# Four 64x64 TensorE tiles for the values, the per-block weights and the low product, and a forward stage with a scaled transform matrix

**Trace summary.** How to read it: one execution, slowest core, us unless ns; L and a number is a source line. 1 busy time by engine, 2 the same in 40 slices (tenths; PEclk the granted TensorE clock), 3 DMA queues, 4 the chain that set the end, 5 groups by cost and what they waited for, 6 DMA issues and landing times. The chain is left out here.

```text
span 4184.4 us, 136748 instructions
## 1 busy us (share of the span) xinstructions
PE 3819.5 (91%) x61200; PEld 2415.1 (58%) x61200; DVE 2733.4 (65%) x3200; ACT 2378.6 (57%) x3721; POOL 1594.7 (38%) x1125
## 2 busy tenths in 40 slices
PE   4797768999999999999999999999999999789998
PEld 1343336666666666666666666666666666433333
DVE  5655534767676777676767666767676676556666
ACT  2454435666666666666666666666666666423232
POOL 0000001455555555555555554545455545500000
PEclk9898887999999999999999999999999999899999
DMA  6665532222322232232222223232323222199999
GB/s 249 241 270 213 198 136 47 43 58 58 70 48 58 58 68 61 48 68 60 58 55 61 63 55 68 55 64 48 66 50 70 58 58 58 32 362 404 404 404 364
DMA packets 738104, 513.35 MB, mean 123 GB/s; under 512 B 610464, under 2 KB 612640, under 8 KB 727328
## 3 DMA queue, kind: packets, MB, share of 16 engines
q1 hardware_dynamic: 694048, 370.88, 32.2%
q10 hardware_dynamic: 34816, 67.12, 4.2%
q0 software_dynamic: 8704, 67.11, 3.9%
HBM read 303.19 MB, written 201.85 MB: 121 GB/s over the span
## 5 line engine op out<-in xcount | busy, mean ns | idle before, releaser
L700 DVE SCALAR_TENSOR_TENSOR psum<-m_h,m_tap_w,psum 128x1024 f32<-128x1024 f32 x1024 | 1320.2, 1289 | 33.8
L497 POOL TENSOR_TENSOR m_hi<-m_hi,m_xc 128x1024 f32<-128x1024 f32 x128 | 303.2, 2369 | 698.3 <-ACT m_hi L549 698.3
L503 POOL TENSOR_TENSOR m_sq<-m_qk 128x512 f32<-128x512 f32 x256 | 266.6, 1041 | 715.4 <-ACT m_qk L579 715.4
L1052 PE MATMUL psum<-i_z_sb,i_idct_h 128*128 128x512 f32 x1024 | 457.2, 600 | 55.8 <-DMA i_z_sb<-z_dram 55.8
L275 PE MATMUL psum<-f_xn,f_dct_h 128*128 128x512 f32 x1024 | 449.7, 602 | 12.8 <-ACT f_xn L235 12.8
L835 PEld LDWEIGHTS psum<-m_wqk,m_xd 64*128 64x128 f32 x4096 | 257.7, 190 | 235.8 <-ACT m_qk L579 163.5
L579 ACT ACTIVATE m_qk<-psum 128x512 f32<-128x512 f32 x512 | 309.2, 604 | 141.9 <-PE psum L835 141.9
L835 PE MATMUL psum<-m_wqk,m_xd 64*128 64x128 f32 x4096 | 304.3, 287 | 84.6 <-ACT m_qk L579 68.0
L1052 PEld LDWEIGHTS psum<-i_z_sb,i_idct_h 128*128 128x128 f32 x1024 | 190.5, 191 | 322.5 <-issue 320.5
L814 PE MATMUL psum<-m_dct_w,m_y_st 128*128 128x128 f32 x2560 | 336.6, 283 | 34.5 <-DMA m_y_st<-y_dram 34.5
L1087 ACT ACTIVATE i_x_sb<-i_x_sb,offset,gain 128x1024 f32<-128x1024 f32 x128 | 151.8, 1232 | 360.1 <-DMA i_x_sb<-x 360.1
(11 more groups left out here) (87 smaller groups left out, 6030.8 us busy)
## 6 DMA issues: line engine op xcount, KB each, us to landing
m_y_st<-y_dram SPq DMA_DIRECT2D x256, 320.0 KB, 5.6
f_x_sb<-x POOLq DMA_DIRECT2D x32, 2048.0 KB, 15.3
y_dram<-f_y_sb SPq DMA_DIRECT2D x64, 1024.0 KB, 6.9
z_dram<-m_out SPq DMA_DIRECT2D x256, 256.0 KB, 4.0
i_z_sb<-z_dram SPq DMA_DIRECT2D x256, 256.0 KB, 10.7
i_x_sb<-x SPq DMA_DIRECT2D x128, 512.0 KB, 12.2
result<-i_o_sb ACTq DMA_DIRECT2D x128, 512.0 KB, 7.5
m_coef<-coef SPq DMA_DIRECT2D x32, 512.0 KB, 6.5
```

Of the source, the lines that this page charges most:

```text
L497: nc.gpsimd.tensor_tensor(part, part, xc[:, rows], ALU.add).then_inc(u_done, 1)
L700: nc.vector.scalar_tensor_tensor(out=conv_acc, in0=rows, scalar=tap_w[:, t:t + 1], in1=conv_acc, op0=ALU.mult, op1=ALU.add).then_inc(tap_s ...
L1052: last = nc.tensor.matmul(psum[:, 2 * (n % 4) + q, :], idct_h[:, k, m * P:(m + 1) * P], z_sb[:, slot, k, q, :], start=(k == 0), stop=(k == 1))
```

**Timings so far.**

| | before |
|---|---|
| median of three runs | 4194.82 us |
| profiled execution | 4186.1 us |
| its span | 4184.4 us |
| TensorE busy | 3819.5 us (91%) |
| VectorE busy | 2733.4 us (65%) |
| ScalarE busy | 2378.6 us (57%) |
| GpSimd busy | 1594.7 us (38%) |

**Task.**

```python
x = x + ref(group_norm(x, 32 groups))            # x: (4, 256, 256, 64) f32, NHWC
# inside ref, MH, MW: 256x256 cosine matrices, K = 8, heads = 4, dim_head = 16
x_dct = einsum('bchw,kw->bchk', x_in, MW); x_dct = einsum('bchw,kh->bckw', x_dct, MH)
x_tri = 8x8 blocks of x_dct                      # (bs, 32*32, 64 positions, 64 channels)
q = l2norm(split(x_tri @ Wq)); k = l2norm(split(x_tri @ Wk)); v = split(x_tri @ Wv)
attn = softmax(einsum('bnhdm,bnhem->bnhde', q, k) * rescale, axis=-1)   # 16x16 per head and block
x2 = (attn @ v, heads joined) @ proj_w + proj_b  # x_low
h1 = gelu(conv1x1(x_dct, c1a)); h1 = gelu(depthwise3x3(h1, c1b))
x_conv = h1 + x_dct; x_high = gelu(conv1x1(x_conv, c2)) + x_conv
x_out = coef * x_low + (1 - coef) * x_high + x_dct
x_out = inverse cosine transform over w, then over h
```

**Patch.** Forward stage: ScalarE no longer normalises the input. The cosine matrix is multiplied by the reciprocal deviation of each row instead, once a batch; TensorE reads the loaded input as it is, and the mean comes back as a bias for each output row, in the addition on VectorE. The input buffer is a ring of nine parts of 1024 columns (before: four quarters of 2048 columns); stores hold 512 columns instead of 1024. The loops are unrolled.

Mix stage: the probabilities are spread over 64 columns (four heads) instead of 32 (two), so that the per-block weights are products on 64x64 tiles, half as many as before on 32x32. Values are eight products on 64x64 tiles instead of four with a block-diagonal 128x128 matrix. The two halves of the channels and the two halves of the blocks use the four tiles in turn, in the low product too, where before only the two tiles on the diagonal were used. The order of the period is changed.

```diff
-                        normalise(0)
-                        for t in range(1, TILES):
-                            normalise(t)
-                            keep_left(t - 1)
-                        keep_left(TILES - 1)
+                    for k in range(2):
+                        nc.scalar.activation(dct_s[:, b % 2, k, :], dct_h[:, k, :], ACT.Identity, scale=rstd[:, k:k + 1]
+                                             ).then_inc(scaled, 1)
...
-                                        last = nc.tensor.matmul(psum[:, bank, :], dct_h[:, k, m * P:(m + 1) * P],
-                                                                xn[:, t % 2, g, k, :], start=(k == 0), stop=(k == 1))
+                                    last = nc.tensor.matmul(psum[:, bank, :], dct_s[:, b % 2, k, m * P:(m + 1) * P],
+                                                            x_sb[:, n % F_SLOTS, k, g, cols],
+                                                            start=(k == 0), stop=(k == 1))
...
+                for n in range(B * PARTS):
+                    add_sides(n)
+                    if n + PARTS < B * PARTS:
+                        row_stats(n + PARTS)
+                    if n % PARTS == PARTS - 1 and n + 1 < B * PARTS:
+                        group_stats(n // PARTS + 1)
...
-                    nc.vector.tensor_tensor(probs[:], logits[:].unsqueeze(2).to_broadcast([P, NB, 2, DH]),
-                                            side_inv[:].unsqueeze(3).to_broadcast([P, NB, 2, DH]), ALU.mult
+                    nc.vector.tensor_tensor(probs[:], logits[:].unsqueeze(2).to_broadcast([P, NB, HEADS, DH]),
+                                            side_inv[:].unsqueeze(3).to_broadcast([P, NB, HEADS, DH]), ALU.mult
...
-                def low(n):
+                def low(n, pair):
...
+                    for m in range(8):
+                        for wide_half in range(2):
+                            spot = 2 * pair + wide_half
+                            r = slice(64 * wide_half, 64 * wide_half + 64)
+                            bank = psum[:, LOW_BANKS[LOW_ORDER[spot]], :].rearrange("p (r w) -> p r w", r=K)
+                            for h in range(2):
+                                last = nc.tensor.matmul(bank[64 * h:64 * h + 64, :, 8 * m:8 * m + 8],
+                                                        rw[par(n, 2)][r, h, 8 * pair + m, :],
+                                                        v[par(n, 2)][r, h, 8 * pair + m, :], start=True, stop=True)
...
-                    nc.tensor.matmul(ring_tile(n, "v", j), v_w,
-                                     xd[par(n, 0)][:, 8 * j:8 * j + 8].rearrange("p w k -> p (w k)"),
-                                     start=True, stop=True).then_inc(ring_full, 1)
+                    for wide_half in range(2):
+                        blocks = slice(16 * wide_half + 8 * part, 16 * wide_half + 8 * part + 8)
+                        for h in range(2):
+                            r = slice(64 * h, 64 * h + 64)
+                            last = nc.tensor.matmul(banks[h][64 * wide_half:64 * wide_half + 64, :], v_w[r, r],
+                                                    xd[par(n, 0)][r, blocks].rearrange("p w k -> p (w k)"),
+                                                    start=True, stop=True)
...
-                        for g in range(4):
-                            r = slice(32 * g, 32 * g + 32)
-                            last = nc.tensor.matmul(bank[r, m * C:(m + 1) * C],
-                                                    probs[r, 8 * j + m].rearrange("p s e -> p (s e)"), wp[r, :],
-                                                    start=True, stop=True)
+                        for wide_half in range(2):
+                            nb = 16 * wide_half + 8 * part + m
                             blk = nb % 2 * T2 + nb // 2
                             for h in range(2):
                                 r = slice(64 * h, 64 * h + 64)
+                                last = nc.tensor.matmul(banks[h][64 * wide_half:64 * wide_half + 64, m * C:(m + 1) * C],
+                                                        probs[r, blk].rearrange("p s e -> p (s e)"), wp[r, :],
+                                                        start=True, stop=True)
...
                 def period(n):
-                    dct(n, 0)
-                    dct(n, 1)
+                    for j in range(5):
+                        dct(n, j)
                     project(n, 0)
-                    dct(n, 2)
-                    dct(n, 3)
+                    c1(n, 0)
+                    c1(n, 1)
                     project(n, 1)
-                    dct(n, 4)
-                    c1(n, 0)
-                    project(n, 2)
-                    c1(n, 1)
                     c1(n, 2)
-                    project(n, 3)
                     c1(n, 3)
                     c1(n, 4)
...
-                    score(n, 0)
+                    score(n, 1)
                     inverse(n, 0)
-                    score(n, 1)
+                    score(n, 2)
                     inverse(n, 1)
-                    score(n, 2)
+                    score(n, 3)
                     inverse(n, 2)
                     k_norms(n)
-                    score(n, 3)
                     inverse(n, 3)
                     c2(n, 0, 1)
                     c2(n, 1, 1)
-                    low(n)
-                    for j in range(4):
-                        values(n, j)
+                    low(n, 0)
+                    values(n, 0)
+                    low(n, 1)
+                    values(n, 1)
```

More of the change, by code:

```diff
@@ L32 @@
 COLS = HW * C
[L33 to L38, removed]
+PART = 1024
+PARTS = COLS // PART
+PART_TILES = PART // BANK
+F_TILES = COLS // BANK
+F_SLOTS, Y_SLOTS, LEFT_KEPT = PARTS + 1, 3, 4
 LEFT_BANKS, RIGHT_BANKS = 2, 4
@@ L61 @@
 NORM_BANK, S_BANK, CONV_BANK = 3, 4, 6
+LOW_ORDER = (0, 2, 1, 3)
 LOW_BANKS = (3, 4, 5, 3)
@@ L91, in forward_phase @@
         rstd = sb("rstd", [P, 2])
-        shift = sb("shift", [P, 2])
+        row_bias = sb("row_bias", [P, 2, 2])
         consts_loaded = sem("consts_loaded")
-        x_loaded = [sem(f"x_loaded{q}") for q in range(QUARTERS)]
+        x_loaded = [sem(f"x_loaded{i}") for i in range(F_SLOTS)]
         zeroed = sem("zeroed")
         stats_done = sem("stats_done")
+        aggregated = sem("aggregated")
         group_mm = sem("group_mm")
@@ L100, in forward_phase @@
         std_done = sem("std_done")
-        xn_ready = sem("xn_ready")
+        rstd_ready = sem("rstd_ready")
+        scaled = sem("scaled")
+        bias_full = sem("bias_full")
+        bias_ready = sem("bias_ready")
         left_full = sem("left_full")
-        left_ready = sem("left_ready")
+        left_kept = sem("left_kept")
         right_full = sem("right_full")
         right_used = sem("right_used")
-        y_stored = [sem(f"y_stored{i}") for i in range(2)]
+        y_stored = [sem(f"y_stored{i}") for i in range(Y_SLOTS)]
         pad_stored = sem("pad_stored")
@@ L120, in _ @@
                                      ).then_inc(pad_stored, 16)
[L121 to L130, removed]
+                for t in range(B * F_TILES):
+                    b, col = t // F_TILES, t % F_TILES * BANK
+                    sp.wait_ge(right_used, 2 * t + 2)
+                    for m in range(2):
+                        sp.dma_start(y_rows[b, 1 + m * P:1 + (m + 1) * P, :, col:col + BANK],
+                                     y_sb[:, t % Y_SLOTS, m]).then_inc(y_stored[t % Y_SLOTS], 16)
                 sp.wait_ge(pad_stored, 2 * B * 16)
-                for slot in range(2):
-                    sp.wait_ge(y_stored[slot], B * QUARTERS * 32 + 1)
+                for slot in range(Y_SLOTS):
+                    sp.wait_ge(y_stored[slot], len(range(slot, B * F_TILES, Y_SLOTS)) * 32)
             @block.gpsimd
             def _(pool):
[L137 to L143, removed]
+                for n in range(B * PARTS):
+                    b, col = n // PARTS, n % PARTS * PART
+                    wait(pool, right_full, (n - F_SLOTS + 1) * 2 * PART_TILES)
+                    for k in range(2):
+                        pool.dma_start(x_sb[:, n % F_SLOTS, k], x_view[b, :, k, :, col:col + PART]
+                                       ).then_inc(x_loaded[n % F_SLOTS], 16)
             @block.vector
@@ L148, in _ @@
                 nc.vector.memset(eps[:], 1e-5).then_inc(zeroed, 1)
[L149 to L154, removed]
@@ L156, in row_stats @@
-                def row_stats(b, q):
-                    dve.wait_ge(x_loaded[q], b * 32 + 32)
+                def row_stats(n):
+                    dve.wait_ge(x_loaded[n % F_SLOTS], n // F_SLOTS * 32 + 32)
                     for k in range(2):
                         for g in range(2):
[L161 to L164, removed]
+                            for t in range(PART_TILES):
+                                spot = g * (COLS // BANK) + n % PARTS * PART_TILES + t
```

(88 more changed lines are left out.)

160 lines of the change are left out of this document (66 added, 94 removed), and 2 rows, old and new, of the table RING.

**Predicted.** The prediction took TensorE to bound the mix and forward stages: 4195 us less 200 in the mix stage and 40 in the forward stage, inverse stage unchanged, gave 3955 us, with a range of 3810 to 4075 us.

**Effect.** Run time stayed within half a per cent, down by 0.28%.

| | before | after |
|---|---|---|
| median | 4185.19 us (16 runs) | 4173.83 us (16 runs) |
| profiled execution's span | 4184.4 us | 4171.1 us |
| TensorE busy | 3819.5 us (91%) | 3597.1 us (86%) |
| VectorE busy | 2733.4 us (65%) | 2816.4 us (68%) |
| ScalarE busy | 2378.6 us (57%) | 2181.2 us (52%) |

The ratio of after to before is 0.9972, with a 95% interval of 0.996 to 0.9985: faster by 0.3%, where 5.7% was forecast (3955 against 4195 us).

A forecast was written before the change was run, and what follows sets the result against it.

The forecast's parts named there:

- The rate of the four tiles: Mix stage: time per record on four 64x64 tiles, deciding between 330 us and 135 us saved in all; about 200 expected.
- the faster of the two rates: Mix stage: four 64x64 tiles really run together at about 17 to 20 ns a record, saving 5 us a period, 330 in all.
- The second rate: Mix stage: loading 64 columns of weights limits products to 34 ns a record, saving 2.1 us a period, 135 us.
- Whatever shortens TensorE there shortens the span until another engine's chain takes over: Mix stage: TensorE, busy 973 of 1000 us, is the bound, so cutting its work cuts the time; about 200 us expected.
- Less what the ring and the later probabilities give back: Mix stage: a deduction for the ring and probabilities twice as wide on VectorE, leaving about 200 us; no separate size given.
- The prediction's other side: Mix stage: four dense tiles lower the clock to about 0.90, adding some 230 us; near 4250 us; slower by over 0.5%: 0.04.
- The forward stage: At three batch boundaries, smaller parts and a spare slot cut TensorE's standing still by about 13 us each: 40 us.

**Why the prediction was wrong.**

The main cause of the measured outcome: in the mix stage TensorE has about 5.5 us a period less to do at full clock (38.1 against 43.6 us, counted record by record), but it stands still for 4.0 us more (5.4 against 1.4) and loses 2.0 us more to the lowered clock (3.0 against 1.0). The period is 46.5 us where it was 46.0. (By the stage's mean clock alone it would be 6.3 us less work and 2.8 us more of clock.) The kernel is faster by 0.3% only because of the forward stage: with the new forward stage and the old mix stage it took 4138.35 us, with both new 4173.83 us.

**The rate of the four tiles: the faster of the two rates came.** The prediction gave two rates, 17 to 20 ns a record with 5 us saved a period, or one limited by weight loads with 2.1 us saved, and took the middle. The per-block weights and the low product run at 18 ns a record (1.16 us for 64), the values' groups of eight at 1.09 to 1.14 us. At full clock these three kinds of groups take 6.9 us a period where they took 12.1: 5.2 us saved. The second rate, read from the norms' 34 ns a record, did not hold for these tiles. (Its sum was high, too: 128 records at 34 ns are the 4.4 us that the weights took before, so the values' 1.7 us would have been nearly all of it.) The Trainium skill says in "TensorE: Matmul & The Clock Gate" (The mechanism) that weight loads to tiles of other rows are pulled ahead of running products. By that rule the weights and the values, whose products alternate between the two row halves, should not be held up by their loads; the trace agrees with its 18 ns a record. The low product, which issues its products in pairs on the same rows, ran at the same 18 ns.

**"Whatever shortens TensorE there shortens the span until another engine's chain takes over": this step failed.** Another chain took over at once, and the prediction, which named the case, gave it next to nothing. TensorE was busy for 973 of 1000 us, but some of that work was only what it did while others were at work. The second convolution, the low product (3.95 us) and the values ran while VectorE and ScalarE made the softmax. The bank that the values need is emptied by ScalarE only behind the softmax's exponent. With the first half of the low product at 1.16 us that wait comes into the open: 3.16 us in every period, 69.5 us in 22 periods. The trace before had it to read: from the start of the second convolution to the first of its banks being emptied it was 5.6 us and another 0.5 for the emptying, and 1.9 + 1.2 us of TensorE's work remain under it, which leaves about 3.0 us, where 3.16 were measured. The new values wait in full, since their first group fills two banks at once, where the first value product before needed only the earlier one. A busy share of 97% says that there is little idle time now, not that there will be none after a cut.

**"Less what the ring and the later probabilities give back": allowed for, and far too small.** The middle of the two rates would have been 230 us and the prediction took 200, so half a microsecond a period was allowed; 4.0 us were measured in standing still alone, 3.2 of them in the one wait, and 0.8 where the next row transform waits for the banks of the values. Nor is it one wait. When ScalarE emptied the second convolution's banks before the exponent, the 3.16 us fell to 0.17 us, but 0.7, 0.3 and 1.4 us appeared at the values and at the steps of the row transform behind them, and the kernel took 4140.59 us instead of 4173.83. In the old order with the new tiles it split into three waits and the time was the same (4189.2 us, 0.9976 of before, against 0.9972). With the second convolution moved ahead of the last two score groups it moved too, and the kernel took 4200.66 us. The likely common ground, argued and not tested by a larger ring, is that each group is now short against the hand-over through a ring of three banks that one engine empties in order.

**The clock: the fall was named, its cause was not.** The prediction's other side had the clock fall to about 0.90 because four dense tiles work at once, and it did fall, from 0.98 to 0.91. But three dense products put into the stand-still, with the four-tile work unchanged, made the kernel 28 us faster (4145.96 us), and the falls of the clock at the stand-still, 37 between 700 and 3400 us with 170 us at the lower level, were gone. Three put among the norms, where TensorE stood still for only 0.4 us a period, added 155 us of work and only 22 us of time (4195.84 us), with the clock at 0.95: the falls among the norms, transposes and scores went from 296 to 106 us. In both, dense work held the clock up. Where it falls hangs on the order as well: with the new tiles in the old order it loses as much (485 against 478 us at the lower level), but always at the waits behind the low product and never among the norms, transposes and scores. The saving itself is thus likely part of the loss: what was taken out was work of the kind that kept the clock in both fillers. What decides between the two places stays open; with the stand-still filled, the falls among the norms grew from 296 to 408 us. The Trainium skill describes under the same title (What's actually happening) a gate that lowers the clock by default and lets activity release it. By that rule less work brings a lower clock, the way in which both fillers came out.

**The forward stage: right.** 40 us were forecast from smaller parts and shorter gaps, 13 us at each of three boundaries between batches. The gap fell by 14.1 us at each, and the mix stage starts 45.5 us earlier.

**A theory of the study that fell.** VectorE's loop through the taps and the softmax (its wider probabilities take 2.29 us) seemed long enough to hold the period up. With two taps of nine cut to a quarter the kernel took 4161.23 us instead of 4173.83, and where ScalarE emptied the second convolution's banks before the exponent 4133.03 instead of 4140.59: 13 and 8 us, where 3.2 us of VectorE's time in each of 64 periods, some 205 us, had been left out.

What stays open as well is how much the mix stage would gain if all its hand-overs were hidden at once; no kernel here did that.

**What to carry to other kernels.**

When the bounding engine's work is cut in a stage where it is nearly always busy, first list what ran under the cut piece: other engines' chains and in-order emptying that it hid. The saving is real only so far as those are shorter than what is left. Count the clock as part of the sum: in a stage with short hand-over gaps and small products, taking dense work out can lower the granted clock. And a filler kernel, with extra work whose result is not used, is a quick test of both: where it costs nothing or makes the kernel faster, the time is not in the work.

**What the runs showed of the hardware.**

- More work made the kernel faster: three unused dense products of 128x512 a period, in a gap of 3.16 us, took 28 us off (4173.83 to 4145.96 us).
- Products on four 64x64 tiles ran side by side, those that share rows too: eight records of 512 columns on them took 1.09 us at full clock, where eight of 512 columns on the whole array took 3.70 us. (Two such groups make the values of a period, about 2.2 us against 3.70 us.)
- The clock's lower level (1.2 instead of 2.4 GHz) makes some groups take 1.7 to 1.8 times as long and others hardly longer: 64 records of the low product took 1.16 or 1.99 us, eight of the values 1.09 or 1.95 us, but 64 of the scores 0.76 or 0.89 us.
- The clock fell with TensorE busy, too: in the kernel after it stood at 0.51 from 2013 to 2020 us, where TensorE was busy for all of the 7.00 us and for 16.98 of the 18 us ahead, the last of it with norms, scores and transposes. Dense products among the norms took most of these falls away (296 to 106 us).
